# Value sums of attention in one run at the end of every second step

**Profiler page.** How to read it: one execution, slowest core, us unless ns; L and a number is a source line. 1 busy time by engine, 2 the same in 40 slices (tenths; PEclk the granted TensorE clock), 3 DMA queues, 4 the chain that set the end, 5 groups by cost and what they waited for, 6 DMA issues and landing times. The chain is left out here.

```text
span 1070.0 us, 17218 instructions
## 1 busy us (share of the span) xinstructions
PE 894.3 (84%) x5298; PEld 468.6 (44%) x5298; DVE 612.9 (57%) x1255; ACT 521.7 (49%) x1238; POOL 333.8 (31%) x430
## 2 busy tenths in 40 slices
PE   0778704678989799999999999999999999974665
PEld 0667601133333244445444444445454545433554
DVE  4776554757766556565666656665656565112444
ACT  1443400055655455565656556555656566742332
POOL 5343510045665421222122222212121212213444
PEclk9998955589998899999999999999999999995555
DMA  6577819927576533351515151624415111116775
GB/s 181 193 266 243 271 46 155 262 86 165 172 159 160 137 56 74 62 95 41 95 48 88 51 95 41 90 66 75 86 45 95 46 37 47 44 35 178 217 224 168
DMA packets 112095, 125.55 MB, mean 117 GB/s; under 512 B 31376, under 2 KB 88976, under 8 KB 112016
## 3 DMA queue, kind: packets, MB, share of 16 engines
q1 hardware_dynamic: 98832, 93.02, 39.1%
q0 software_dynamic: 8960, 27.34, 7.6%
q10 hardware_dynamic: 4224, 4.19, 1.2%
HBM read 71.61 MB, written 52.50 MB: 116 GB/s over the span
## 5 line engine op out<-in xcount | busy, mean ns | idle before, releaser
L739 ACT ACTIVATE prob<-ps_s 128x512 f32<-128x512 f32 (+3 forms) x768 | 344.0, 493 | 224.6 <-PE ps_s L876 222.1
L767 DVE TENSOR_REDUCE neg_max<-ps_ring 128x1 f32<-128x512 f32 (+3 forms) x432 | 274.5, 668 | 170.4 <-PE ps_ring L847 83.0
L847 PE MATMUL ps_ring<-k_stack,q_stack 96*128 96x512 bf16 (+3 forms) x768 | 251.6, 350 | 42.4 <-DMA k_stack<-parts_scratch 25.3
L876 PE MATMUL ps_s<-q_stack,k_stack 99*128 99x512 bf16 (+3 forms) x768 | 244.9, 335 | 9.0 <-DMA q_stack<-max_part 9.0
L684 POOL TENSOR_SCALAR_AFFINE_SELECT prob<-prob 128x512 f32<-128x512 f32 x128 | 80.5, 633 | 431.0 <-ACT prob L739 430.9
L890 PE MATMUL ps_o<-prob,v_ext 128*32 128x512 f32 (+3 forms) x1536 | 165.1, 503 | 3.4 <-POOL prob L684 3.0
L767 DVE TENSOR_REDUCE neg_late<-ps_ring 128x1 f32<-128x512 f32 (+3 forms) x176 | 107.6, 639 | 75.9 <-PE ps_ring L850 73.1
L907 PE MATMUL ps_gu<-we,sx 128*128 x288 | 150.4, 603 | 0.0
L847 PEld LDWEIGHTS ps_ring<-k_stack,q_stack 96*128 96x128 bf16 x768 | 76.4, 100 | 144.6 <-DVE neg_max L767 61.8
L876 PEld LDWEIGHTS ps_s<-q_stack,k_stack 99*128 99x128 bf16 x768 | 75.0, 99 | 115.8 <-ACT prob L739 45.4
L673 POOL DMA_INDIRECT y_scratch<-slot_out,slot_in x72 | 70.3, 976 | 120.7 <-ACT slot_out L728 103.9
(11 more groups left out here) (133 smaller groups left out, 1054.1 us busy)
## 6 DMA issues: line engine op xcount, KB each, us to landing
parts_scratch<-part SPq DMA_DIRECT2D x96, 128.0 KB, 2.6
q_stack<-parts_scratch SPq DMA_DIRECT2D x96, 128.0 KB, 4.6
k_stack<-parts_scratch SPq DMA_DIRECT2D x96, 128.0 KB, 7.3
slots_scratch<-we POOLq DMA_DIRECT2D x8, 1156.5 KB, 7.8
slot_in<-slots_scratch SPq DMA_DIRECT2D x72, 128.5 KB, 2.1
rows<-xn_scratch SPq DMA_DIRECT2D x32, 256.0 KB
y_in<-y_scratch SPq DMA_DIRECT2D x32, 256.0 KB, 2.8
we<-in_x SPq DMA_DIRECT2D x8, 512.0 KB, 4.6
```

Of the source, the lines that this page charges most:

```text
L739: nc.scalar.activation(prob[:, s % P_SETS, h, :w], ps_s[:, U % S_BANKS, :w], ACT.Exp, scale=SCALE).then_inc(exp_done, 1)
L767: return nc.vector.tensor_reduce(dst, src, AX.X, ALU.max, negate=True)
L847: last = nc.tensor.matmul(ps_ring[:, slot, w * r:w * (r + 1)], q_stack[:PR, n % STACKS, h + r, P * j:P * (j + 1)], k_stack[:PR, n % STACKS ...
L876: nc.tensor.matmul(ps_s[:, U % S_BANKS, :w], k_stack[:SR, n % STACKS, h, P * i:P * (i + 1)], q_stack[:SR, n % STACKS, h, first:first + w], ...
```

**Timings so far.**

| what | before |
|---|---|
| time, median of 3 runs | 1075.88 us (1070.49 to 1076.0) |
| the profiled execution | 1071.6 us, span 1070.0 us |
| TensorE busy | 894.3 us, 84% of the span |
| VectorE, ScalarE, GpSimd busy | 612.9, 521.7, 333.8 us |
| 300 to 400 us | TensorE 88.43 us busy, granted clock 0.91 |
| 400 to 500 us | TensorE 99.27 us busy, granted clock 1.00; VectorE 61.49, ScalarE 58.97 |
| 600 to 700 us | TensorE 99.28 us busy, granted clock 1.00; VectorE 61.06, ScalarE 59.38 |
| 900 to 940 us | TensorE 40.00 us busy of 40; VectorE 9.19 |
| value sums (L890) | 1536 instructions, 165.1 us |

**Computes.**

```python
xn = layernorm(x)                                   # x: 4 x 1024 x 256, f32
q, k, v = (split_heads(xn @ W + b) for W, b in ((Wq, bq), (Wk, bk), (Wv, bv)))
scores = where(causal, einsum('bhqd,bhkd->bhqk', q, k) / sqrt(16), -inf)
attn = einsum('bhqk,bhkd->bhqd', softmax(scores), v) @ Wo + bo
ffn = 0
for e in range(8):                                  # w_e: the router's weight, 0 outside the top two
    g, u = clip(silu(xn @ Wg[e]), -7, 7), xn @ Wu[e]
    ffn += ((g * u) @ Wd[e]) * w_e
out = x + attn + ffn
```

**Patch.** The sums of two steps are put out back to back at the end of every even step: those of the step two back and of the step one back. Odd steps end without sums. The number of probability buffers and all waits inside the sums stay.

```diff
-LAG = 2
 P_SETS = 3
...
-                    before = NS * n + s - LAG
-                    if before >= 0:
-                        sums(before // NS, before % NS)
+                    if s % 2 == 0 and (n or s):
+                        for before in (NS * n + s - 2, NS * n + s - 1):
+                            sums(before // NS, before % NS)
                     ring((n, s, "sums"))
                     if k and s % 2 == 0:
                         down(k - 1, experts[k - 1])
-            for s in range(NS - LAG, NS):
+            for s in (NS - 2, NS - 1):
                 sums(GROUPS - 1, s)
```

**Forecast.** The prediction took TensorE as the limit from 400 to 900 us. Its terms, +7 for waits net of savings, -3 for the last groups and +6 for the first four, gave +10 us, less some slack: 1084 us, range 1068 to 1097.

**Outcome.** New time over old: 1.0289, so slower.

The changed kernel takes 1104.72 us (median of 4; 1104.22 to 1108.24) against 1075.18 us for the kernel before in the same comparison: ratio 1.0289, 95% interval 1.026 to 1.0319, so 29.5 us slower. The profiled execution has a span of 1102.7 us, 32.7 us above the one of before.

What follows compares the result with a forecast made beforehand.

Steps and rivals of the forecast that it cites:

- What joining saves: Every second entry into and exit from the 32-column value matmuls: 0.24 us for each of 96 pairs, 23 us.
- What comes back as waits: TensorE waiting for VectorE in odd steps: net +0.4 us in three of six pairs, about +0.7 us a group.
- The first four groups: Masks needed one step earlier stand behind GpSimd's scatters: +1 to +3 us a group, +6 us in all.
- The last group: The end of the kernel, without maxima: joining saves 2 to 3 us there.
- The strongest way to the other side: VectorE idles at even steps' ends, its lag is absorbed, two thirds of 23 us stay: 1062 us; chance of faster 0.22.

**Why the prediction was wrong.**

The kernel got slower, as forecast, and by waits for VectorE, as forecast, but the time, 1104.72 us, lies above the range of 1068 to 1097. The main cause of the measured outcome: the change takes the value sums out of the odd steps, and TensorE then waits there for VectorE, so that most of the time taken out comes back as waiting (3.9 of 5.2 us a group), while the moved sums lengthen the even steps by 4.1 us a group. A steady group got 2.73 us longer, and ten of them are 27.3 of the 32.7 us between the profiled spans. That it is the place is shown by a kernel that makes the same joined runs at the end of the odd steps: 1054.71 us, 20.1 us faster than before. The number of probability buffers, which that place needs to be four, is not behind it: with four and the sums at the even ends the kernel took 1107.34 us.

- **What joining saves: right.** The forecast was 0.24 us for each pair of runs, from 0.15 us on leaving the 32-column matmuls and 0.09 ahead of them. In the kernel after, a run of 128 and 512 columns lasts 1.22 us up to the next matmul; the 128-wide run alone took 0.36, so the second half costs 0.86, where a 512-wide run by itself took 0.99 (915.41 to 916.40 in the trace before) and 0.09 for its entry: 0.22 us saved. The Trainium skill, TensorEngine Tiling (Array Packing), Key Properties, says that changing the tiling mode drains TensorE; the trace agrees, with 0.15 us on leaving.
- **What comes back as waits: mis-sized, and this is the step that failed.** The forecast put the net of a pair of steps at +0.4 us where the odd step has 512-wide maxima (three of six) and at nothing or -0.2 in the other three: +0.7 us a group, where 2.73 was measured. From the two timelines (medians over eight groups), the stretches from the transpose of an odd step to that of the even step behind it went from 2.86, 3.06 and 2.92 us to 2.86, 2.87 and 2.91 in the three wide steps, and from 2.66, 3.02 and 2.95 to 2.54, 2.52 and 2.40 in the three others. Together that gives back 1.37 us. What was taken out is three runs of 0.99 to 1.00 us, one each of 0.79, 0.57 and 0.36, and six entries of 0.09: 5.2 us. So, by this reckoning, 3.9 us of waits arose per group, and no odd step gave back all that it lost. The wide steps, from which sums of 0.57, 0.99 and 0.36 us were taken, have 2.0 us of it, near the 0.6 us each that was forecast. The other 1.9 us arose in the three steps where the forecast had waits of at most the 0.24 us that joining saves. The sums taken out there are longer, 0.99, 0.79 and 0.99 us. A likely reason, which no run separates, is that the silu and the product of the expert tile are VectorE's in every odd step, and the row normalisation in two of these three, whatever the width of the maxima. The even steps grew by 4.1 us; 4.1 - 1.37 = 2.7.
- **VectorE, not ScalarE: shown, but for the split of the rest.** With VectorE's maxima taken over half of their columns the gap between the two orders fell from 29.5 to 17.1 us (1080.06 against 1062.94), and from 2.73 to 1.39 us a group. With ScalarE's exponentials halved besides, it stayed at 17.3 us (1079.1 against 1061.83), so they have no part in what is left. That ends in waits for VectorE too: with halved maxima TensorE's weight loads waited 27.7 us for it from 500 to 800 us in the changed order and 11.7 in the order of before, 8.6 of the 27.7 for the product, which in the order of before was never waited for. The gate that ScalarE computes ahead of the silu was not varied, but the silu waited 5.8 us for it in both orders. No run shortened the silu and the product, so how the rest divides between them and what is left of the maxima stays open.
- **The first four groups: the delay came, and the kernel before had one of its own.** Some +6 us were forecast from masks that stand behind GpSimd's scatters. The waits did come: TensorE waited 13.3 us for masks, against 3.0 before, and the maxima in the third group were split 6.7 us late (322.31 against 315.63), in the fourth 3.8. But in the fifth they were only 0.5 us late (409.61 against 409.08). Just ahead of that group TensorE of the kernel before stands 4.27 us for a DMA, the first tile of the experts' inputs, and the changed kernel 0.4. The forecast had no such wait:

```profile
367.96 0.69 PE L900 MATMUL ps_x<-ident,slot_in 128*128 128x128 f32 x2 [4.27 <-DMA slot_in<-slots_scratch]
```

- **The last group: wrong in sign.** A gain of 2 to 3 us was forecast, as no maxima are left there. It took 2.3 us longer, and with exponentials halved it was still about 2 us longer than in the order of before (50.7 against 48.8 us from the last split to the last sum). The experiments don't say which wait that is.
- **The output phase** is 2.5 us longer, in code that the change leaves alone; one profile of each kernel doesn't tell that from chance.

The strongest way to the other side, that VectorE's lag would be absorbed since it idles at the ends of even steps, did not come. (It was put at 1062 us; two thirds of 23 us off 1075.88 are 1060.5.) The ring has two banks, so TensorE can run only two maxima ahead: in the kernel after VectorE idled 1.86 us behind an even step, until its next maximum at 628.33, and that time could not be used for the odd step that followed.

**What to carry to other kernels.**

Small work of a full engine that sits right behind a burst of another engine's work is not only cost: it is the time in which the other catches up. Before moving it, take from the timeline how late the first dependent instruction behind it would be without it; here one was held already with the sums in place, at 612.12 us by a product that ended at 612.06, which told that nothing could be gained in that step by taking them out. With the joined runs in the steps where VectorE needs the time the kernel was 20 us faster than before; with them in the others it was 30 us slower.

**What the runs showed of the hardware that was not expected.**

TensorE's busy share did not rank these kernels. From 600 to 700 us it was 99.28 us in 100 before and 98.45 with the joined runs in odd steps, whose groups are 1.85 us shorter. In the kernel before, the weight load that waits for VectorE's product until 612.12 stands beside a matmul that counts as busy from 611.79 to 612.18. The Trainium skill, Perfetto Trace Analysis, Identifying the Most-Contended Engine, says that matmul busy share is not a good measure of how close a kernel is to its roofline, and names the share of peak FLOPs and the busy share of weight loads instead; the trace agrees as to the latter: 48.84 us before, 47.15 in the changed kernel and 51.98 with the runs in odd steps, in the order of their speed.
